# Routed experts over 208 tiles found on the chip from the counts, in place of all 384 tiles of the capacity

## The chip, the cores and the metric

The kernel runs on one core of a Trainium2 chip. The time is the device time of one execution in microseconds; the median of several executions is compared. TensorE is called PE here (PEld its weight loads), VectorE DVE, ScalarE ACT, GpSimd POOL and the queue engine SP.

## The reference, cut to what matters

A small language-model block on 8 sequences of 512 tokens with width 128: a convolutional tower of 8 layers, one differential attention, and a mixture of experts. Only the last is touched:

```python
E, K, F, D = 64, 6, 64, 128
C = int(N * K * 2.0 / E)                       # N = 4096 tokens, so C = 768 rows of capacity for each expert
topk_p, topk_i = top_k(softmax(x @ router_w.T + bias), K)
# the (token, expert) pairs in token order take slots 0, 1, 2, ... of their expert; from slot C on they are dropped
y[e, slot] = (silu(x[e, slot] @ w_gate[e].T) * (x[e, slot] @ w_up[e].T)) @ w_down[e].T
out[token] = x_in[token] + shared(x[token]) / 2 + sum over its kept experts of gate * y[e, slot]
```

The router's biases are spread, so that some experts get far more than C rows and many get few.

## The kernel before

**Three blocks, one after the other**: `tower`, `attention` and `experts`, each a block of instructions on all engines that ends for all of them before the next begins. Synchronisation is by counting semaphores written out by hand; each engine does its instructions in program order.

**tower.** SP loads the tokens and weights and, at L150 to L155, fills `rows_x` (the DRAM tensor `dispatched`, E x 768 rows of 128 floats) with zeros, in 48 blocks of 512 KB, beside the convolutions.

**attention.** A software pipeline of 10 time steps `t` with 4 groups `g` each, 40 steps (t, g), each with 16 units `u`. Stage M (row maxima, DVE) works on sequence t, X (exponentials, ACT) two groups behind it, T (output projection) and R (router) further behind. SP does one round trip a step for the maxima (`rows_stored`, `rows_loaded`). After the router, POOL scatters each kept row of a routed sequence into `rows_x` at slot e*768 + slot by indirect DMA (L1174). `sidx` holds these indices, `picked` the same plus one, 0 for a dropped pick. `Macc` holds for each partition and expert the sum of the masks so far. Only the first SPARSE = 6 of the 8 sequences go by slots; the last DENSE = 2 are computed densely, so as not to wait for their routing.

**experts, first stage.** Work goes by pairs of experts. SP loads for each pair p 2 x 6 tiles of 128 rows (`load_rows`, 768 KB), the pair's gate and up weights `wgu` and down weights `wdn` (`load_weights`), four pairs ahead. A unit v is half a pair: three tiles of each of the two experts, 64 units in all, whether the slots hold rows or not. For each unit:
- PE `turn` (L1651): six transposes of `rows` into PSUM `px`; ACT `take` (L1741): copies to `xT`
- PE `up` (L1626): gate and up for both experts, each expert on one half of the array's columns, into `pg` and `pu`
- ACT `gate` (L1747): silu of `pg` into `act_g`; DVE `hidden` (L1793): times `pu`, into `hid`
- PE `down` (L1636): three times 64x128 products for each expert, from the two halves of the rows of the array, expert j into bank `py` j
- DVE `leave` (L1802): two copies of `py` into `yt`; SP `leave` (L1571): after each pair, 768 KB of `yt` to `rows_y` (DRAM `expert_out`)

PE's order is turn(v+2), up(v+1), down(v). DVE does hidden(v+1), leave(v) and, for every second of the first 48 units, `shares` of one tile of tokens (L1812, L1816, L1819): the gate of each kept pick. POOL has nothing to do in this stage.

**experts, second stage.** PE runs the two dense sequences through all experts and the shared experts, in 66 steps (`dense_up`, L1690 and L1691, `down_dense`, L1699, `shared_up`, `shared_down`), with the gates spread over partitions by SP (`spread`). Meanwhile POOL, which has waited for every store of `rows_y` (`y_written`), fetches for each of 24 tiles of tokens its six expert rows by indirect DMA (L1914, `got<-expert_out,idx`), 144 in all, and DVE adds them up (`add_row`, L1848). SP stores the results.

## Time and profile before

| | |
|---|---|
| median of 3 runs | 1390.89 us (1390.37 to 1391.40) |
| the profiled execution | 1385.81 us, its span 1384.0 us |
| tower | 0 to 400 us |
| attention | 400 to 970 us |
| experts, first stage | 970 to 1178 us |
| experts, second stage | 1178 to 1384 us |
| PE, DVE, ACT, POOL busy over the span | 91%, 72%, 51%, 57% |
| TensorE's mean granted clock | 0.962 of full speed |

The page of the profile gives busy time for 40 equal slices; a table of windows gives it for chosen stretches. The chain of waits goes back from the last instruction to what released each step. PE's busy time is modelled from pipelined matmuls, so a full PE is not PE at its peak. An fp32 matmul shows as two instructions. Of an indirect DMA the profile shows its issue on POOL and the time from issue to landing.

### The profile page before, as it was taken

How to read it: one execution, taken by the hardware profiler on the slowest of the kernel's cores; microseconds unless marked ns; L12 is line 12 of the kernel's file. 1: busy time of each engine (PE TensorE's matmuls, PEld its weight loads, DVE VectorE, ACT ScalarE, POOL GpSimd, SP SyncE). 2: the span in 40 equal slices, each digit the busy share in tenths (PEclk: the TensorE clock that was granted, in tenths of full speed). 3: DMA queues.
4: the chain of work that ended last, by engine and by line, in shares of the span. 5: the costliest groups of instructions: out<-in, count | busy, mean ns of one | idle time of the engine just before them, and what ended most of it. 6: DMA issues, size and time to landing. Idle time of an engine off the chain costs nothing. (4 is left out here: it accounts for less than half of the span.)

```text
span 1384.0 us, 26337 instructions
## 1 busy us (share of the span) xinstructions
PE 1253.4 (91%) x8116; PEld 756.4 (55%) x8116; DVE 1001.3 (72%) x2235; ACT 709.6 (51%) x1426; POOL 783.3 (57%) x895
## 2 busy tenths in 40 slices
PE   6999999999927999899999998983899999999994
PEld 5999999999912333333333332332555555444442
DVE  6677777777628889898989897963477764677775
ACT  3655555555523777676767776671444444222221
POOL 2988888888725134877778786461000000677774
PEclk9999999999967999999999999996899999999997
DMA  7970000000043432516151514000788887567797
GB/s 203 406 312 1 0 0 0 0 0 0 1 105 78 96 93 60 143 43 150 45 141 34 134 50 112 10 9 0 270 284 285 282 286 246 171 188 185 192 168 94
DMA packets 98285, 168.79 MB, mean 122 GB/s; under 512 B 18607, under 2 KB 59958, under 8 KB 94998
## 3 DMA queue, kind: packets, MB, share of 16 engines
q1 hardware_dynamic: 88982, 152.17, 35.3%
q0 software_dynamic: 9216, 15.58, 6.8%
q8 instruction: 40, 0.66, 0.2%
q14 instruction: 47, 0.39, 0.1%
HBM read 95.97 MB, written 74.97 MB: 124 GB/s over the span
## 5 line engine op out<-in xcount | busy, mean ns | idle before, releaser
L1315 DVE TENSOR_REDUCE nm<-ps_m 128x1 f32<-128x512 f32 x512 | 339.1, 680 | 63.9 <-PE ps_m L855 60.7
L1044 ACT ACTIVATE ex<-ps_e 128x512 f32<-128x512 f32 x512 | 287.0, 598 | 129.2 <-PE ps_e L870 127.8
L1914 POOL DMA_INDIRECT got<-expert_out,idx x144 | 141.3, 981 | 260.0 <-DMA expert_out<-yt 216.5
L855 PE MATMUL ps_m<-stack 96*128 96x512 bf16 x512 | 198.8, 393 | 37.0 <-DMA stack<-parts_scratch 18.2
L870 PE MATMUL ps_e<-stack 98*128 98x512 bf16 x512 | 195.5, 384 | 9.0 <-ACT ex L1044 6.2
L1174 POOL DMA_INDIRECT dispatched<-R,sidx x144 | 142.1, 987 | 64.7 <-issue 46.0
L184 POOL TENSOR_TENSOR z_tower<-y_tower,rstd 128x512 f32<-128x512 f32 x128 | 133.1, 1040 | 56.5 <-DVE rstd L467 52.5
L855 PEld LDWEIGHTS ps_m<-stack 96*128 96x128 bf16 x512 | 51.5, 101 | 185.5 <-DVE nm L1315 131.9
L842 PE MATMUL ps_o<-ex,Vx 128*32 128x512 f32 x1024 | 138.9, 614 | 4.2 <-ACT OT L1050 3.4
L350 ACT ACTIVATE sq<-y_tower 128x512 f32<-128x512 f32 x128 | 80.8, 631 | 105.5 <-DVE y_tower L455 105.5
L455 DVE TENSOR_TENSOR y_tower<-y,both 128x512 f32<-128x512 f32 x128 | 88.3, 690 | 60.7 <-PE y L281 56.2
L462 DVE TENSOR_REDUCE sumsq<-sq 128x4 f32<-128x512 f32 x128 | 87.7, 685 | 37.3 <-ACT sq L350 37.3
L1773 ACT ACTIVATE act_g<-pg 128x512 f32<-128x512 f32 x66 | 39.4, 597 | 132.5 <-PE pg L1691 132.5
L870 PEld LDWEIGHTS ps_e<-stack 98*128 98x128 bf16 x512 | 49.8, 98 | 80.4 <-ACT ex L1044 61.8
L234 PE MATMUL t<-ident_t,z_tower 128*128 128x128 f32 x544 | 81.9, 274 | 5.0 <-DVE z_tower L445 2.6
L1793 DVE TENSOR_TENSOR hid<-pu,act_g 128x384 f32<-128x384 f32 x64 | 35.5, 555 | 70.3 <-ACT act_g L1747 70.2
L1741 ACT ACTIVATE xT<-px 128x384 f32<-128x384 f32 x128 | 56.1, 488 | 55.9 <-PE px L1651 55.7
L272 PE MATMUL y<-conv_w,pair 128*128 (+1 forms) x512 | 78.1, 275 | 0.0
L1636 PEld LDWEIGHTS py<-wdn,hid 64*128 64x128 f32 x768 | 47.8, 187 | 39.2 <-issue 39.2
L1864 DVE TENSOR_TENSOR hid<-hid,act_g 128x512 f32<-128x512 f32 x66 | 45.7, 692 | 30.7 <-ACT act_g L1773 30.7
L234 PEld LDWEIGHTS t<-ident_t,z_tower 128*128 128x128 f32 x544 | 64.1, 142 | 6.0 <-DVE z_tower L445 3.1
L272 PEld LDWEIGHTS y<-conv_w,pair 128*128 128x128 f32 x512 | 67.2, 192 | 0.0
(259 smaller groups left out, 2783.3 us busy)
## 6 DMA issues: line engine op xcount, KB each, us to landing
dispatched<-zrow SPq DMA_DIRECT2D x48, 512.0 KB, 5.7
rows<-dispatched SPq DMA_DIRECT2D x32, 768.0 KB, 5.2
expert_out<-yt SPq DMA_DIRECT2D x32, 768.0 KB, 3.8
gates_spread<-dense_gates SPq DMA_DIRECT2D x128, 128.0 KB
stack<-parts_scratch SPq DMA_DIRECT2D x32, 384.0 KB, 6.9
parts_scratch<-parts SPq DMA_DIRECT2D x30, 384.0 KB, 2.5
stack<-parts_scratch SPq DMA_DIRECT2D x32, 256.0 KB, 6.0
wgu<-in_experts_gu SPq DMA_DIRECT2D x64, 128.0 KB, 2.0
```

Of the source, the lines that this page charges most:

```text
L184: pool.tensor_tensor(z[:, c % RING], y[:, c % RING], rstd[:, c % RING, :].unsqueeze(2).to_broadcast([P, QT, D]), ALU.mult).then_inc(z_read ...
L234: last = pe_.transpose(dst[:, q * P:(q + 1) * P], src[:, q, :], ident[:])
L272: last = pe_.matmul(mid[:, h, :], pair[:, s, h * P:(h + 1) * P], W[:, layer, n, 1, :], start=True, stop=True)
L455: dve.tensor_tensor(y[:, c % RING].rearrange("p (e h) d -> p e (h d)", e=2), ps_y[c % 2][:].rearrange("p (e h) d -> p e (h d)", e=2), both ...
L462: dve.tensor_reduce(sumsq[:, c % RING, :], sq[:, c % 2, :].rearrange("p (q d) -> p q d", q=QT), AX.X, ALU.add).then_inc(sumsq_ready, 1)
L842: last = pe.matmul(ps_o[32 * j:32 * j + 32, :], Vx[p][:, c, 2 * gg + j % 2, :], ex[:, 4 * (c % 2) + j, :], start=(c == 0), stop=(c == QT - 1))
L855: pe.matmul(ps_m[M_BANK[u]][:], stack[par][2 * mp_][0:KT, h, q * P:(q + 1) * P], stack[par][2 * mp_ + 1][0:KT, h, :], start=True, stop=Tru ...
L870: pe.matmul(ps_e[u % 2][:], stack[p][2 * m_ + 1][0:KM, h, c * P:(c + 1) * P], stack[p][2 * m_][0:KM, h, :], start=True, stop=True).then_in ...
L1044: act.activation(ex[:, 4 * (c % 2) + u % 4, :], ps_e[u % 2][:], ACT.Exp, scale=float(HD) ** -0.5).then_inc(exp_done, 1)
L1174: pool.indirect_dma_start(dram["rows_x"], bass.IndirectOffsetOnAxis(ap=sidx[:, q, k:k + 1], axis=0), R[par][:, q, :], None, bounds_check=E ...
L1315: dve.tensor_reduce(nm[:, g % 2, u:u + 1], ps_m[M_BANK[u]][:], AX.X, ALU.max, negate=True).then_inc(max_ready, 1)
L1914: pool.indirect_dma_start(got[m % NG][:, k, :], None, dram["rows_y"], bass.IndirectOffsetOnAxis(ap=idx[:, m, k:k + 1], axis=0)).then_inc(g ...
```

## The change

The first stage of `experts` runs over 52 units of four tiles ("quads"), 208 tiles in all, in place of 64 units of six. 208 is the bound: 6 x 512 x 6 kept rows fill at most 144 tiles and 64 experts add at most one part tile each, rounded to a multiple of four. Which expert each of the 208 tiles belongs to, and where its rows lie, is found on the chip.

- **tower**: the zero fill covers `rows_y` too (75 more blocks of 512 KB). `rows_y` gets a spare region behind it, which takes what unused tiles write.
- **attention**, at step t = 8, g = 1, with `Macc` complete for the six sequences: PE sums `Macc` over partitions to counts for each expert, DVE compares them with 0, 128, ... to numbers of tiles (`ntiles`), PE takes running sums with `tri_f`, DVE compares tile numbers with them (`passed_by`), and PE turns this into `taken_by` (the expert of each of the 208 tiles) and, for `read_from` and `written_to`, the place of each chunk of four rows (2 KB). A tile past the last one used reads a clamped chunk, the last of `rows_x`, and writes to the spare region. The slots' base moves from e*768 + 1 to e*768 + 4.
- **weights**: all experts' gate and up weights (4 MB) and down weights (4 MB, on both halves of the partitions) are loaded once into the space of the attention's `stack` tiles, at steps (7, 2) and (8, 2), when their old use is over. `wgu` is gone; the dense stage reads its weights from the held ones and loads only `wdn`.
- **first stage**: POOL fetches each quad's 512 rows by an indirect DMA of 128 chunks of 2 KB (`fetch`, four quads ahead) and stores its results by another (`put_back`). DVE reads four experts' numbers into registers and copies their gate and up weights from the held ones into `gu` (`pick_gate_up`, two quads ahead); ACT does the same for the down weights into `dn` (`pick_down`, one ahead). `down` uses tiles of 64 rows by 32 columns, with all four tiles of a quad in one bank.
- loops of this stage are written out, not `Fori`; `X`, `rows`, `xT`, `got` and others share memory by `carve`.

```diff
 ZROWS = 8
+CHUNK = 4
+LANE = P // CHUNK
+QUADS = -(-((SPARSE * S * TOPK + E * (P - 1)) // P) // 4)
+TILES = 4 * QUADS
...
             sp.wait_ge(zeros_ready, 1).then_inc(sp_passed, 1)
-            filled = rows_x.rearrange("(a p r) c -> a p (r c)", p=P, r=ZROWS)
-            with sp.Fori(0, E * CAP // (P * ZROWS)) as i:
-                sp.dma_start(filled[i], zrow[:]).then_inc(zeros_written, 16)
+            for filled in (rows_x, rows_y):
+                count = filled.shape[0] // (P * ZROWS)
+                filled = filled.rearrange("(a p r) c -> a p (r c)", p=P, r=ZROWS)
+                with sp.Fori(0, count) as i:
+                    sp.dma_start(filled[i], zrow[:]).then_inc(zeros_written, 16)
...
@@ attention, SP
+                if (t, g) == (B - 1, 2):
+                    sp.wait_ge(smm_done, 4 * UNITS * (B - 1))
+                    for w in range(2):
+                        sp.dma_start(gate_up[:, w], io["experts_gu"][:, w]).then_inc(weights_in[0], 16)
+                if (t, g) == (B, 2):
+                    sp.wait_ge(smm_done, 4 * UNITS * B)
+                    for lane in range(2):
+                        sp.dma_start(downs[FF * lane:FF * lane + FF], io["experts_dn"]).then_inc(weights_in[1], 16)
...
@@ attention, PE
+                    if (t, g, u) == (B, 1, 8):
+                        pe.wait_ge(tiles_chain, 2)
+                        pe.matmul(ps_m[1][0:E, 0:1], tri_f[0:E, 0:E], ntiles, start=True, stop=True
+                                  ).then_inc(tiles_summed, 1)
...
@@ attention, DVE
+                        dve.tensor_scalar(passed_by, tiles[0:E, 6:6 + TILES], ends[:, 0:1], None, ALU.is_ge
+                                          ).then_inc(tiles_chain, 1)
...
+                        dve.tensor_scalar(taken_by, ps_m[0][0:1, 0:TILES], float(E - 1), None, ALU.min)
+                        dve.tensor_tensor(place, ps_m[2][:, 0:QUADS], tiles[:, 6 + TILES:6 + TILES + QUADS], ALU.add
+                                          ).then_inc(tiles_chain, 1)
+                        dve.wait_ge(tiles_chain, 7)
+                        dve.tensor_scalar(read_from, place, float(E * CAP // CHUNK - 1), None, ALU.min)
+                        dve.tensor_scalar(written_to, place, 1.0, None, ALU.add)
...
@@ experts, PE
+            def turn(v):
+                pe.wait_ge(rows_in[v % RING], 16 * (v // RING) + 16)
+                if v >= 2:
+                    pe.wait_ge(x_out, v - 1)
+                for n in range(CHUNK):
+                    last = pe.transpose(ps_x[v % 2][:, n * P:(n + 1) * P], rows[v % RING][:, n * D:(n + 1) * D], ident[:])
+                last.then_inc(x_turned, 1)
+
+            def up(v):
+                pe.wait_ge(x_out, v + 1)
+                pe.wait_ge(gu_picked, v + 1)
+                if v >= 2:
                     pe.wait_ge(hid_ready, v - 1)
                 for w, ps in enumerate((ps_g, ps_u)):
+                    for a in range(4):
+                        lane, pair = a % 2, a // 2
+                        last = pe.matmul(ps[v % 2][FF * lane:FF * lane + FF, pair * P:(pair + 1) * P],
+                                         gu[v % 2][:, a, FF * w:FF * w + FF], xT[v % 2][:, a * P:(a + 1) * P],
+                                         start=True, stop=True)
                 last.then_inc(gu_done, 1)
 
+            def down(v):
+                pe.wait_ge(hid_ready, v + 1)
+                pe.wait_ge(dn_picked, v + 1)
+                if v >= 2:
+                    pe.wait_ge(y_ready, v - 1)
+                for n in range(CHUNK):
+                    for a in range(4):
+                        lane, pair = a % 2, a // 2
+                        at = pair * P + n * LANE
+                        last = pe.matmul(ps_y[v % 2][LANE * a:LANE * a + LANE, n * D:(n + 1) * D],
+                                         hid[FF * lane:FF * lane + FF, v % 2, at:at + LANE],
+                                         dn[v % 2][FF * lane:FF * lane + FF, pair, :], start=True, stop=True)
                 last.then_inc(down_done, 1)
...
@@ experts, ACT
+            def pick_down(v):
+                _, taker = nc.values_load_multi_w_load_instructions(
+                    taken_by[0:1, 4 * v:4 * v + 4], engines=[mybir.EngineType.Activation], min_val=0, max_val=E - 1,
...
+                if v >= 2:
+                    act.wait_ge(down_done, v - 1)
+                for a in range(4):
+                    at = slice(FF * (a % 2), FF * (a % 2) + FF)
+                    last = act.activation(dn[v % 2][at, a // 2, :],
+                                          downs[at, bass.ds(taker[a], 1), :].rearrange("p a d -> p (a d)"), ACT.Copy)
+                last.then_inc(dn_picked, 1)
...
@@ experts, DVE
+            def pick_gate_up(v):
+                _, taker = nc.values_load_multi_w_load_instructions(
+                    taken_by[0:1, 4 * v:4 * v + 4], engines=[mybir.EngineType.DVE], min_val=0, max_val=E - 1,
...
+                if v >= 2:
+                    dve.wait_ge(gu_done, v - 1)
+                for a in range(4):
+                    last = dve.tensor_copy(gu[v % 2][:, a].rearrange("p (w f) -> p w f", w=2).unsqueeze(2),
+                                           gate_up[:, :, bass.ds(taker[a], 1), :])
+                last.then_inc(gu_picked, 1)
...
+            pick_gate_up(0)
+            pick_gate_up(1)
+            hidden(0)
+            for v in range(QUADS):
+                if v + 1 < QUADS:
+                    hidden(v + 1)
+                leave(v)
+                if v + 2 < QUADS:
+                    pick_gate_up(v + 2)
+                if v % 2 and v // 2 < SPARSE_TILES:
+                    shares(v // 2)
...
@@ experts, POOL
+            def fetch(v):
+                if v >= RING:
+                    pool.wait_ge(x_turned, v - RING + 1).then_inc(pool_passed, 1)
+                pool.indirect_dma_start(rows[v % RING], None, rows_x,
+                                        bass.IndirectOffsetOnAxis(ap=read_from[:, v:v + 1], axis=0)
+                                        ).then_inc(rows_in[v % RING], 16)
+
+            def put_back(v):
+                pool.wait_ge(y_ready, v + 1).then_inc(pool_passed, 1)
+                pool.indirect_dma_start(rows_y, bass.IndirectOffsetOnAxis(ap=written_to[:, v:v + 1], axis=0),
+                                        yt[v % AHEAD][:], None, bounds_check=E * CAP // CHUNK + TILES * LANE,
+                                        oob_is_err=False).then_inc(y_written[v % AHEAD], 16)
```

`taken_by`, `read_from` and `written_to` are in place before the experts' block begins. ACT does take(v+2), gate(v+1), pick_down(v+1) for each v; POOL does fetch(v+4), put_back(v). The second stage is as before but for its weights.

## Rows read from the trace of the kernel before

**Rows 1.** The page in 40 slices of 34.6 us

```profile
PE   6999999999927999899999998983899999999994
...
PEclk9999999999967999999999999996899999999997
...
GB/s 203 406 312 1 0 0 0 0 0 0 1 105 78 96 93 60 143 43 150 45 141 34 134 50 112 10 9 0 270 284 285 282 286 246 171 188 185 192 168 94
```

**Rows 2.** Windows: us, busy PE, PEld, DVE, ACT, POOL, clock, DMA, GB/s

```profile
975.00:1178.30 203.30, 201.92 (x1665) 120.92 (x1665) 130.47 (x262) 88.80 (x193) 0.00 (x0) 0.99 0.80 279
1178.30:1366.00 187.70, 185.94 (x470) 85.07 (x469) 129.82 (x267) 43.59 (x73) 139.26 (x142) 1.00 0.76 173
```

**Rows 3.** Chain of waits from 1050 to 1060 us: start, us, what

```profile
1051.48 0.87 PE py L1636 x12
1052.35 0.81 PE px L1651 x6
1053.16 0.80 PE pg L1626 x4
1053.95 0.65 PE pu L1626 x4
```

**Rows 4.** Chain of waits near the end

```profile
1366.46 0.94 POOL got L1914
1367.40 0.30 issue
1367.70 9.65 DMA got<-expert_out,idx
```

**Rows 5.** Timeline of PE in the attention

```profile
601.84 1.07 PE L842 MATMUL ps_o<-ex,Vx 128*32 128x512 f32 x8
...
608.90 1.12 PE L806 MATMUL psC<-zT,wproj 128*128 128x512 f32 x2 [0.17 <-ACT zT L986]
```

**Rows 6.** Timeline in the first stage: start, us, what

```profile
1050.34 0.55 DVE L1812 TENSOR_TENSOR same<-picks,picked 128x384 f32 x1
...
1051.73 0.55 DVE L1819 TENSOR_REDUCE share<-taken 128x384 f32 x1
...
1054.53 0.94 PE L1636 MATMUL py<-wdn,hid 64*128 64x128 f32 x12
1054.64 0.49 ACT L1747 ACTIVATE act_g<-pg 128x384 f32<-128x384 f32 x1 [0.91 <-PE pu L1626]
1055.17 0.56 DVE L1793 TENSOR_TENSOR hid<-pu,act_g 128x384 f32<-128x384 f32 x1 [1.49 <-ACT act_g L1747]
```

**Rows 7.** Instructions on act_g: duration ns minimum, median, maximum

```profile
L1773 ACT ACTIVATE act_g<-pg x66: 597/597/598, 1180.3 to 1362.5; 128x512 f32<-128x512 f32 x66
L1864 DVE TENSOR_TENSOR hid<-hid,act_g x66: 684/692/694, 1180.9 to 1364.3; 128x512 f32<-128x512 f32 x66
...
L1793 DVE TENSOR_TENSOR hid<-pu,act_g x64: 546/557/560, 981.3 to 1175.8; 128x384 f32<-128x384 f32 x64
```

**Rows 8.** SP's register instruction; a 4 KB load, us to landing

```profile
L1548 SPq MOVE wgu<-in_experts_gu x28: 29/29/29, 987.1 to 1155.3; - x28
...
gb<-in_L_tok_b SPq DMA_DIRECT2D x2, 4.0 KB, 1.7
```

**Rows 9.** Instructions on mask, and the cast of idx

```profile
L428 DVE TENSOR_SCALAR mask<-tok x8: 419/638/1307, 16.9 to 36.9; 128x512 f32<-128x512 int32 x8
...
L1787 DVE CAST idx<-picked x1: 183/183/183, 970.4 to 970.4; 128x192 int32<-128x192 f32 x1
```

**Rows 10.** Timeline of PE at the first stage's start

```profile
981.48 0.87 PE L1626 MATMUL pg<-xT,wgu 128*64 128x384 f32 x4
```

**Rows 11.** The page's queues, and tok's 256 KB load

```profile
q0 software_dynamic: 9216, 15.58, 6.8%
...
tok<-in_x SPq DMA_DIRECT2D x1, 256.0 KB, 3.7
```

**Rows 12.** A window in the tower during the zero fill

```profile
50.00:100.00 50.00, 50.00 (x451) 50.00 (x451) 34.73 (x68) 29.05 (x68) 42.97 (x50) 1.00 0.94 372
```

More of the change, by code:

```diff
@@ L553, in constant_loads, with attention @@
     return loads
-consts_count = 16 * 23
-def attention(nc, io, X, H2, Z2, picks, picked, dram, consts, consts_in, passed, over):
+consts_count = 16 * 24
+def attention(nc, io, X, H2, Z2, picks, picked, stacks, index, dram, consts, consts_in, weights_in, passed, over):
     with ExitStack() as ctx:
@@ L1465, with carve, held_weights, experts @@
 PAIRS = E // 2
-TILES = CAP // P
-HALF = TILES // 2
-COLS = HALF * P
 AHEAD = 4
-def experts(nc, io, H2, Z2, picks, picked, dram, ident, shw, shd, out, passed):
+ROWS_END = 6 * S
+def carve(X, start, *shapes):
+    flat, views = X[:].rearrange("p b e j -> p (b e j)"), []
+    for rows, width in shapes:
+        views.append(flat[0:rows, start:start + width])
+        start += width
+    return views
+def held_weights(stacks):
+    flat = stacks[:].rearrange("p b j h t -> p b (j h t)").bitcast(F32)
+    return (flat[:, 0].rearrange("p (w e f) -> p w e f", w=2, e=E),
+            flat[:, 1].rearrange("p (e d) -> p e d", e=E))
+def experts(nc, io, X, H2, Z2, picks, picked, stacks, index, dram, ident, shw, shd, weights_in, out, passed):
     with ExitStack() as ctx:
@@ L1618, in _ @@
         def _(pe):
-            def up(v, half, par):
-                pe.wait_ge(x_out, 2 * v + 2)
-                if not (isinstance(v, int) and v < 2):
+            def turn(v):
[5 more added lines that the diff above has]
+                last.then_inc(x_turned, 1)
@@ L1628, in up @@
                 last.then_inc(gu_done, 1)
-            def down(v, half, par):
+            def down(v):
                 pe.wait_ge(hid_ready, v + 1)
-                if not (isinstance(v, int) and v == 0):
-                    pe.wait_ge(y_ready, 2 * v)
-                for k in range(HALF):
-                    for j in range(2):
-                        last = pe.matmul(ps_y[j][:, k * P:(k + 1) * P],
-                                         hid[FF * j:FF * j + FF, half, k * P:(k + 1) * P],
-                                         wdn[par][FF * j:FF * j + FF, :], start=True, stop=True)
-                last.then_inc(down_done, 1)
@@ L1641, in turn @@
-            def turn(i, n):
-                v, half, par = UB * i + n, n % 2, (n // 2) % AHEAD
-                if half == 0:
-                    pe.wait_ge(rows_in[par], LOADS * (i + n // UB) + LOADS)
-                for j in range(2):
-                    m = 2 * v + j
-                    if not (isinstance(m, int) and m < 2):
-                        pe.wait_ge(x_out, m - 1)
-                    for k in range(HALF):
-                        last = pe.transpose(ps_x[j][:, k * P:(k + 1) * P],
-                                            rows[par][:, j, half * HALF + k, :], ident[:])
-                    last.then_inc(x_turned, 1)
+                pe.wait_ge(dn_picked, v + 1)
@@ L1751, in _ @@
                 act.activation(gT[:, bb, :], ps_y[bb][0:E, :], ACT.Copy).then_inc(gates_copied, 1)
-            take(0, 0)
-            take(1, 1)
-            gate(0, 0)
-            def body(i, last):
-                for n in range(UB):
-                    if n + 2 < UB or not last:
-                        take(UB * i + n + 2, n % 2)
-                    if n + 1 < UB or not last:
-                        gate(UB * i + n + 1, (n + 1) % 2)
-            with act.Fori(0, PAIRS // AHEAD - 1) as i:
-                body(i, False)
-            body(PAIRS // AHEAD - 1, True)
+            act.wait_ge(weights_in[1], 32)
+            take(0)
+            take(1)
+            gate(0)
+            pick_down(0)
+            for v in range(QUADS):
+                if v + 2 < QUADS:
+                    take(v + 2)
+                if v + 1 < QUADS:
+                    gate(v + 1)
+                    pick_down(v + 1)
             for n in range(STEPS):
@@ L1937, in build @@
         consts_in = ctx.enter_context(nc.semaphore("attention_consts_in"))
-        with nc.sbuf_tensor("X", [P, B, 2, PAIRED + 2], F32) as X:
-            over = tower(nc, io, X, dram["rows_x"], constant_loads(consts, io), consts_in, passed)
-            attention(nc, io, X, H2, Z2, picks, picked, dram, consts, consts_in, passed, over)
-        experts(nc, io, H2, Z2, picks, picked, dram, consts[0], consts[13], consts[14], out, passed)
+        X = ctx.enter_context(nc.sbuf_tensor("X", [P, B, 2, PAIRED + 2], F32))
+        if True:
+            over = tower(nc, io, X, dram["rows_x"], dram["rows_y"], constant_loads(consts, io), consts_in, passed)
+            stacks = ctx.enter_context(nc.sbuf_tensor("stacks", [P, 2, 4, HEADS, S], BF16))
+            index = carve(X, ROWS_END, [1, TILES], [P, QUADS], [P, QUADS])
+            weights_in = [ctx.enter_context(nc.semaphore(f"experts_{name}_in")) for name in ("gate_up", "down")]
+            attention(nc, io, X, H2, Z2, picks, picked, stacks, index, dram, consts, consts_in, weights_in, passed, over)
+            experts(nc, io, X, H2, Z2, picks, picked, stacks, index, dram, consts[0], consts[14], consts[15],
+                    weights_in, out, passed)
 def host_constants():
```

235 lines of the change are left out of this document (122 added, 113 removed).

## The prediction, made before the changed kernel was timed

> **What bounds it now.** I read the page first, then one table of windows for the two stages that the change splits. [rows 1] show where the time lies: PE is at nine tenths or more in most slices (counted from 0), and its clock is low only where PE is: slices 11 and 27, the seams of the three blocks (tower, attention, experts). The experts' block has two stages [rows 2]: from 975.0 to 1178.3 us the routed tiles, in which PE is busy 201.9 of 203.3 us, and from 1178.3 to 1366 the two dense batches, PE again full and POOL busy 139 of 188. The chain of waits inside the first stage is all PE [rows 3]: transposes 0.81, gate 0.80, up 0.65, down 0.87, so 3.13 us for a unit of six tiles, and 64 units are 200 us. In the same table DVE is busy 130 us and ACT 89: there is room beside PE, but DVE's is only a third.
>
> Behind the stage stands the gather: POOL waits for the last store of expert_out, then issues 144 indirect loads at 0.94 + 0.30 us, and the last of them landed 9.65 us after its issue [rows 4]. 144 x 1.25 us is 180, as long as PE's dense stage. So both run from the end of the first stage, and what this end moves, the kernel's end moves, one for one.
>
> **What goes.** 64 units of six tiles become 52 units ("quads") of four. Per quad PE turns 4 tiles, runs 16 passes for gate and up and 32 for down (an fp32 matmul is two instructions: the gate's two are x4 in [rows 3]). The rates are there: gate and up, 1.45 for four pairs of 384 columns (the two 64-column halves run together), so 0.36 a pair, 0.12 for 128 columns, and eight pairs 0.96. Down runs six pairs in 0.87, 0.145 each. The new down has tiles of 64 rows by 32 columns; I take it that four run at once, since ps_o's eight passes of 512 columns on 32-column tiles took 1.07 where two full-width passes took 1.12 [rows 5]. Eight groups of 0.145 are 1.16. Transposes: 0.81 x 4/6 = 0.54. PE's sum is 2.66 a quad, 138 us for 52, against 200. If PE stayed the bound, 62 us would go. It does not.
>
> **What comes, and where it lies.** Each quad's weights are now picked on the chip: DVE reads four registers from SBUF and makes four 128x128 copies into gu, ACT the same with four 64x128 copies into dn. The order is a ring: up(v+2) waits for pick(v+2) on DVE, which stands behind leave(v), which waits for down(v); and hidden(v+1) stands before leave(v) and waits for up(v+1) through the gate. I follow one turn from the first matmul of up:
>
> - gate may start at 0.96 + 0.11 = 1.1 (down began at 1054.53, the gate at 1054.64 [rows 6]). 256 columns on ACT: 0.49 at 384 there and 0.60 at 512 [rows 7] give 0.39. Ends 1.5.
> - hidden, 0.04 later (1055.13 to 1055.17), 256 columns from 0.555 and 0.692 [rows 7]: 0.42. Ends 1.95.
> - down starts at 0.96 and ends at 2.1; leave starts at 2.2 and copies 512 columns, 0.69 by the same row of hid. Ends 2.9.
> - the register load. No row shows one. Lower end: a register instruction on a queue, 0.03 each (MOVE, [rows 8]), so 0.1 for four, wholly under leave. Upper end: a small transfer from issue to landing, 1.7 us [rows 8]. A read over the memory path without a queue lies between; I take the middle, 0.9. It can be issued once leave has gone out, so it ends at 3.15, of which 0.25 sticks out past leave.
> - four copies. A 128x192 cast from SBUF took 0.183 [rows 9]; with one register operation ahead of each, 0.16 a copy, 0.65. Ends 3.8. Ends of the bound: 0.1 and 0.25 each.
> - 0.1 to the first matmul of up(v+2): **3.9 us a quad**.
>
> The shares (three operations, from 1050.34 to 1051.73 + 0.55 in [rows 6], 1.94 us) follow the picks of every second quad. They end at 5.74, the next hidden could start at 5.43, but its leave has to wait for down until 6.1 in any case: 0.06 a time, 1.5 us for 24. ACT's turn is 0.6 + 0.39 + 0.9 + 4 x 0.2 = 2.7 us, under 3.9; if its load took 1.7, 3.5, still hidden.
>
> The Trainium skill has a price for the load: "Runtime: NRT & Kernel Launch", section Instruction fetch mechanics, gives about 200 ns a register, read from HBM. By it the four cost 0.8, a quad 3.8 and the stage 5 us less than my sum; no row here shows one.
>
> The stage: the first transposes to the second up took 6.4 us (975.04 to 981.48; [rows 10]), on a slow clock and with an ACT table load, and I keep them; 50 turns of 3.9 are 195; shares 1.5; from the last up to the dense stage 2.1 + 1.15 = 3.2. Together 206.1 against 203.3: **+2.8 us**.
>
> The rest. The fetch and the put-back are POOL's: two indirect DMAs, 2 x 1.25 = 2.5 us a quad, under 3.9, rows requested four quads ahead. At the start the first fetch (0.94 to issue, [rows 4], and some 3.7 to land) takes the place of loads that also kept PE waiting, until 975.0: nothing. At the end the last put_back takes POOL 0.94 to issue, longer than SP's: +0.6. Tiles that hold nothing all fetch one clamped 2 KB piece. There are many: q0 moved 15.58 MB, of which 144 x 64 KB is the gather, so about 12,000 of 18,432 rows were kept, some 94 full tiles and at most 64 part ones of the 208. But a 256 KB load of tok, 128 times the same 2 KB, landed in 3.7 us [rows 11], hidden by the ring of four. The zero fill grows from 48 to 123 blocks of 512 KB, about 39 MB or 105 us more of DMA at 372 GB/s; in a window with the fill PE was busy 50.00 of 50 us [rows 12], so the tower is PE's, and it ends in slice 11, near 400 us [rows 1]: nothing. The 8.4 MB of held weights (22 us of DMA) come in attention steps (7,2) and (8,2), where DMA is nearly idle (slices 25 to 27 of [rows 1], by the attention's tail); the first stands on SP ahead of the next maxima round trip, which has most of a step (555 us over 40 of them, 14 each): 0 to 5, I take 0. The tile search adds three visits of PE and ten small DVE operations at step (8,1), where DVE no longer has row maxima to take; PE waits twice for DVE: +1. The dense stage loses 3.6 MB of wgu loads, but PE is its bound: 0.
>
> Sum: 2.8 + 0.6 + 1 = +4.4, 0.3%. The profiled execution's span of 1384.0 becomes 1388.4. It ran 1385.8 where the three timed runs have a median of 1390.9; carried over, 1395.3, and **1396** with 0.7 for the maxima round trip costed at nothing.
>
> **Rivals.**
>
> - *The load is short or runs early* (0.22). At 0.3 us it is under leave: a turn of 3.65; with copies of 0.1 as well, 3.4. The stage is then 12 to 25 us shorter than in my sum: 1371 to 1384. For it: leave holds the engine for 0.69 us, and nothing in the trace says that a register read has to wait for the engine. This is the other side, and a turn of 3.81 is the point from which it decides (50 x 0.09 is the 4.4 us).
> - *The picks take longer* (0.29). put_back(v) is released by the end of leave(v), as the picks are, and the next fetch follows at once. DVE's tensor_scalar on mask took 0.42 at least, and up to 1.31 while POOL ran a tensor_tensor [rows 9]. If POOL's 0.94 us of issue holds the copies off, a turn is 4.5 (put_back issues from 2.95 to 3.9, the copies behind it); with a load of 1.7, 4.7; both, 5.3. 1407 to 1465. Against it: descriptors may need the shared port only briefly; no plain copy of DVE stood beside an indirect DMA in this trace. The Trainium skill's "SBUF — State Buffer", Who interferes with whom, says a DVE copy in a two-port mode and GpSimd block each other fully; mask agrees with it for tensor_scalar (1.31 beside 0.42).
> - *Down's tiles take turns* (0.05). Lanes 0 and 1 use different rows of the array and now write one bank, py; before they wrote two. Sixteen groups instead of eight: leave 1.15 later, a turn of 5.0, +55: 1450. The Trainium skill's "TensorEngine Tiling (Array Packing)", Restrictions and Gotchas, says that different row tiles cannot access one PSUM bank at a time; only the run can show what it costs.
> - *The clock falls* (0.03). PE would be busy 2.65 of 3.9. In [rows 1] it was high in every slice with PE at eight tenths or more but one, 28, which begins cold, and low where PE was at two or three; at seven, slice 12, it was 0.7. At half clock up and down add 2.1: +50 if half the time.
> - *Empty tiles' fetches are late* (0.03). The last gathers, most of whose picks were dropped and read row 0, took 9.65 us to land [rows 4], in a slice that moved 94 GB/s [rows 1]; if a fetch had half of that, 256 KB would take 5.2 us, 1.3 over the turn, on some 23 empty quads: +30.
>
> That tiles are not skipped can't be: the 52 quads are fixed in the program.
>
> **How the numbers follow.** My case, a turn of 3.7 to 4.1, has 0.38: stage -7 to +13, so 1386 to 1406; of it 0.10 is faster, 0.08 within 0.2% and 0.20 slower. 0.2% (2.8 us) is about what a measurement of this kernel can tell from no change. Faster: 0.22 + 0.10 = 0.32; same 0.08; slower 0.60. The range takes in the short load and most of the long picks: 1374 to 1442.
>
> **What the profile after would show.** PE in the stage at about 65 to 70%, with a gap before each up that ends on DVE's gu; 3.9 us from one up to the next; leave starting as down ends; a gap of 0.2 to 0.3 between leave and the first pick; py's passes starting in groups of four; POOL near 50% busy. A gap of over 0.5 before the picks means the load; picks of 0.3 and more mean POOL; py in twos means the bank. PE at over 90% would make the ring itself wrong, and the time 1330.

## The result, and the profile after

The kernel with the change takes **1369.24 us** (median of four, 1368.35 to 1370.45) against 1390.84 for the kernel before, run beside it: a ratio of 0.9845, 95% interval 0.9828 to 0.9862. It is 1.55% faster, where 0.3% slower was forecast, and 4.8 us under the lower end of the range. The span of the profiled execution went from 1384.0 to 1366.5 us.

The page of the kernel after, in 40 slices (the answer to [rows 1]), and its windows of the two stages (columns as in [rows 2]; the second one runs from the gather's first issue to its last):

```profile
PE   6999999999936999999999898895577777999995
...
PEclk9999999999976999999999999998699999999997
```

```profile
974.80:1162.60 187.80, 142.59 (x2705) 111.38 (x2705) 122.50 (x375) 116.22 (x313) 99.01 (x101) 0.98 0.46 150
1167.80:1352.00 184.20, 181.99 (x465) 83.54 (x463) 129.21 (x269) 42.98 (x72) 140.62 (x144) 1.00 0.71 152
```

The first stage lasts 187.8 us where it lasted 203.3, and PE, full before, is busy 142.6 us of it (76%) at the high clock (2.4 GHz). PE lost 59 us of work, and the stage gave back a quarter of that; the rest became idle time. From the second stage's first matmul (1162.55 us, 1178.29 before) to the kernel's end 204.0 us pass where 205.7 passed. So the prediction's frame holds: the stage stopped being PE's and became a chain of waits. What has to be explained is its pace. One turn of it, from the timeline of the kernel after (start, us, what, and the idle time before it with what ended it, which the profile infers):

```profile
1044.73 0.66 PE L1692 MATMUL pg<-X,gate_up_picked 128*64 128x128 f32 x8 [0.85 <-ACT X L1789]
...
1045.75 1.08 PE L1706 MATMUL py<-down_picked,hid 64*32 64x128 f32 x32
1045.86 0.38 ACT L1797 ACTIVATE act_g<-pg 128x256 f32<-128x256 f32 x1 [1.19 <-PE pu L1692]
1046.27 0.42 DVE L1863 TENSOR_TENSOR hid<-pu,act_g 128x256 f32<-128x256 f32 x1
...
1046.32 1.27 ACT L1807 ACTIVATE down_picked<-stacks 64x128 f32 x4
...
1046.76 0.66 PE L1681 MATMUL px<-ident,X 128*128 128x128 f32 x4
1046.93 0.69 DVE L1870 COPY yt<-py 128x512 f32<-128x512 f32 x1 [0.23 <-PE py L1706]
1047.54 0.62 DVE L1855 COPY gate_up_picked<-stacks 128x128 f32 x4
1047.61 0.60 ACT L1789 ACTIVATE X<-px 128x512 f32<-128x512 f32 x1
...
1048.26 0.66 PE L1692 MATMUL pg<-X,gate_up_picked 128*64 128x128 f32 x8 [0.85 <-ACT X L1789]
```

Counted from the up at 1044.73: gate 1.13, hidden 1.54, leave 2.20, first pick 2.81, last pick's end 3.43, next up 3.53. The forecast had 1.1, 1.54, 2.2, 3.15, 3.8 and 3.9. Everything up to leave is as worked out. The gap of 0.2 to 0.3 us between leave and the first pick is absent: the pick begins 0.61 us after leave began, 0.08 before leave's end. The register loads can be seen by asking the trace for their lines (duration in ns, minimum, median, maximum; then first and last start), first VectorE's, then ScalarE's:

```profile
L1849 DVEq TENSOR_LOAD <-X x52: 338/344/601, 970.6 to 1157.3; - x52
...
L1855 DVE COPY gate_up_picked<-stacks x208: 216/221/240, 971.3 to 1158.3; 128x128 f32 x104
...
L1800 ACTq TENSOR_LOAD <-X x52: 304/308/517, 979.8 to 1159.7; - x52
```

Four registers take 0.34 us, not 0.9. DVEq is VectorE's queue: it goes out 0.01 us after leave starts and ends while leave has half its time to run.

The ends of the stage, from PE's timeline, and of the gather, from the chain (answers to [rows 10] and [rows 4]):

```profile
974.82 1.08 PE L1681 MATMUL px<-ident,X 128*128 128x128 f32 x4 [2.44 <-DMA X<-dispatched,X]
...
980.67 0.66 PE L1692 MATMUL pg<-X,gate_up_picked 128*64 128x128 f32 x8
...
1158.60 0.66 PE L1692 MATMUL pg<-X,gate_up_picked 128*64 128x128 f32 x8 [1.40 <-issue]
...
1162.55 1.12 PE L1739 MATMUL pu<-Z,shw 128*128 128x512 f32 x2
```

```profile
1351.69 0.30 issue
1351.99 7.91 DMA stacks<-expert_out,idx
```

From 980.67 to 1158.60 are 50 turns: 3.56 us each.

One thing in these rows is a trap. The profile says that each up was released by ScalarE's copy X (take, L1789), both in the timeline and in the waits from 985 to 1150 us (engine, line, what it waited for; us, times, longest):

```profile
ACT act_g L1797 <- PE pu L1692: 55.9, 47, 1.5
PEld pg L1692 <- ACT X L1789: 46.0, 43, 1.3
...
PE pg L1692 <- ACT X L1789: 37.0, 43, 1.1
...
DVE yt L1870 <- PE py L1706: 10.6, 45, 0.3
```

The chain of waits follows it, and goes through ScalarE's picks and take. But take ended 0.05 us before up and VectorE's last pick 0.10 before, and in the code up(v+1) needs take(v+1), which was done a turn earlier. So two theories went to the chip: **A**, the prediction's ring, up, gate, hidden, leave, picks on VectorE, up; and **B**, the chain's, up, gate, ScalarE's picks, take, up. Under A the load's price decides the result only by what sticks out from under leave; under B VectorE's part never mattered and the prediction was wrong at its root.

### The profile page after: what moved, and what is told of

It reads as the page before. It is cut to its first block and busy times, and to the rows that moved or that the text cites. A ratio compares the mean times of both kernels' runs of the same rounds, so it can differ in the third digit from the quotient of the medians.

```text
span 1366.5 us, 28866 instructions
## 1 busy us (share of the span) xinstructions
PE 1195.6 (87%) x9169; PEld 748.2 (55%) x9169; DVE 996.9 (73%) x2365; ACT 736.7 (54%) x1546; POOL 887.3 (65%) x999
## 5 line engine op out<-in xcount | busy, mean ns | idle before, releaser
L875 PE MATMUL ps_m<-stacks 96*128 96x512 bf16 x512 | 199.5, 395 | 37.1 <-DVE nm L1352 17.4
L890 PE MATMUL ps_e<-stacks 98*128 98x512 bf16 x512 | 195.1, 383 | 8.2 <-ACT ex L1081 5.7
L2000 POOL DMA_INDIRECT stacks<-expert_out,idx x144 | 141.6, 983 | 46.1 <-issue 43.0
L875 PEld LDWEIGHTS ps_m<-stacks 96*128 96x128 bf16 x512 | 51.7, 102 | 185.5 <-DVE nm L1352 132.4
L1981 POOL DMA_INDIRECT expert_out<-yt,X x52 | 53.0, 1019 | 74.5 <-DVE yt L1870 71.9
L890 PEld LDWEIGHTS ps_e<-stacks 98*128 98x128 bf16 x512 | 49.7, 98 | 78.2 <-ACT ex L1081 58.8
L1692 PE MATMUL pg<-X,gate_up_picked 128*64 128x128 f32 x416 | 34.7, 285 | 42.3 <-ACT X L1789 38.7
L1807 ACT ACTIVATE down_picked<-stacks 64x128 f32 x208 | 64.1, 308 | 5.8 <-issue 0.3
```

Source lines behind the costliest of these rows:

```text
L875: pe.matmul(ps_m[M_BANK[u]][:], stack[par][2 * mp_][0:KT, h, q * P:(q + 1) * P], stack[par][2 * mp_ + 1][0:KT, h, :], start=True, stop=Tru ...
L890: pe.matmul(ps_e[u % 2][:], stack[p][2 * m_ + 1][0:KM, h, c * P:(c + 1) * P], stack[p][2 * m_][0:KM, h, :], start=True, stop=True).then_in ...
L1692: last = pe.matmul(ps[v % 2][FF * lane:FF * lane + FF, pair * P:(pair + 1) * P], gu[v % 2][:, a, FF * w:FF * w + FF], xT[v % 2][:, a * P:( ...
L1807: last = act.activation(dn[v % 2][at, a // 2, :], downs[at, bass.ds(taker[a], 1), :].rearrange("p a d -> p (a d)"), ACT.Copy)
L2000: pool.indirect_dma_start(got[m % NG][:, k, :], None, dram["rows_y"], bass.IndirectOffsetOnAxis(ap=idx[:, m, k:k + 1], axis=0)).then_inc(g ...
```

## The experiments

All start from the kernel after; swap_fetch has the edit of picks_first as well, and swap_split those of both. "Turn" is the distance from one up to the next, mean of the 51 (median in brackets where they differ). Ratios are to the kernel before, run in the same session on the same chip. dve_load4 and act_load4 turned out to be the kernel after once more, and gave 0.9883 and 0.9890 where it had given 0.9845, so ratios of different sessions can differ by 0.005 without a cause in the kernel.

| run | turn, us | median, us | ratio (95%) |
|---|---|---|---|
| the change | 3.55 | 1369.2 | 0.9845 (0.9828 to 0.9862) |
| dve_load4 | 3.54 | 1371.2 | 0.9883 (0.9859 to 0.9906) |
| act_load4 | 3.55 | 1372.7 | 0.9890 (0.9869 to 0.9910) |
| static_gu | 3.53 | 1371.7 | 0.9885 (0.9864 to 0.9906) |
| picks_first | 3.42 (3.21) | 1365.0 | 0.9838 (0.9816 to 0.9861) |
| dve_loads_used | 8.23 (8.39) | 1609.8 | 1.1593 (1.1563 to 1.1623) |
| act_loads_used | 4.28 | 1414.1 | 1.0193 (1.0163 to 1.0222) |
| swap_fetch | 3.03 | 1345.4 | 0.9683 (0.9645 to 0.9720) |
| swap_split | 2.93 | 1339.1 | 0.9645 (0.9613 to 0.9677) |
| loads_aligned | 5.06 (4.55) | 1451.3 | 1.0449 (1.0392 to 1.0506) |
| loads_single | 4.51 (4.41) | 1419.4 | 1.0220 (1.0191 to 1.0248) |
| one_pick | 3.28 | 1355.6 | 0.9756 (0.9736 to 0.9775) |
| act_one_pick | 3.54 | 1370.6 | 0.9867 (0.9848 to 0.9885) |

**dve_load4 and act_load4: three more loads that never ran.**

```diff
-                _, taker = nc.values_load_multi_w_load_instructions(...)
+                for _ in range(4):
+                    _, taker = nc.values_load_multi_w_load_instructions(...)
```

> VectorE's register load for the picks is issued four times in place of once in every turn; the four copies use the registers of the last. In the trace after the change one such load took 0.34 us and lay wholly under leave. Theory A (the ring of a turn runs over VectorE: up 1.1, gate 0.38, hidden 0.42, leave beside the load 0.61, four picks 0.62, up): the three further loads have no cover, 3 x 0.34 = 1.0 us a turn, over 50 turns +51 us, about 1421 us. Theory B (the chain of waits taken at its word, up waits for ScalarE's take): VectorE has time left, no change to +10 us, 1369 to 1379. If loads queue up behind each other without waiting (only the last one's result is waited for), A gives less, 0.2 us each, +30 us.

> The same three further register loads, on ScalarE ahead of its four copies of the down weights (0.31 us each in the trace after the change). Theory A: ScalarE ends its take over 1.1 us before the next gate is due, so 0.93 us more a turn is covered: no change, 1367 to 1373. Theory B (up is held by ScalarE's take, which follows these copies): 0.93 us a turn, +46 us, about 1415.

Neither tested anything. The row of the loads in dve_load4's trace still has 52 of them:

```profile
L1850 DVEq TENSOR_LOAD <-X x52: 340/343/601, 970.6 to 1157.4; - x52
```

A load whose registers nobody reads was left out when the program was compiled. The two serve as the kernel after, measured again.

**static_gu: no load on VectorE at all.**

```diff
-                _, taker = nc.values_load_multi_w_load_instructions(...)
...
-                                           gate_up[:, :, bass.ds(taker[a], 1), :])
+                                           gate_up[:, :, (4 * v + a) % E:(4 * v + a) % E + 1, :])
```

> VectorE's register load is left out and the four copies of gate and up weights read fixed experts (so these tiles are computed with other experts' weights); the copies' number and size stay. Theory A with the load under leave: the first copy can start when leave ends and no sooner, 0 to 0.06 us a turn, so 1366 to 1370. The prediction's price of the load (0.9 us, of which 0.25 sticks out) would give -12 us, 1357; a load that isn't covered at all -17 us, 1352.

The ratio is that of the two no-change kernels, within 0.0005. In the timeline of this kernel on VectorE the first pick still begins 0.61 us after leave:

```profile
1047.95 0.69 DVE L1867 COPY yt<-py 128x512 f32<-128x512 f32 x1 [0.23 <-PE py L1706]
1048.56 0.62 DVE L1852 COPY gate_up_picked<-stacks 128x128 f32<-128x128 f32 x4
```

So the register load costs nothing in the kernel after: this settles that step. The one trace of it is that the turns of 3.8 us, three in the kernel after, are absent here in the middle of the stage. In two of the three the load took its 0.34 us, and one of the picks behind it started 0.38 us after the one before it, not 0.13.

**picks_first: leave out of the ring.**

```diff
-                leave(v)
                 if v + 2 < QUADS:
                     pick_gate_up(v + 2)
+                leave(v)
```

> On VectorE the picks for the quad after next are put ahead of leave; nothing else. Theory A: the ring loses leave (0.69) on turns without shares: up 1.1, gate to 1.5, hidden to 1.92, load under hidden, first pick about 2.05, last about 2.7, next up at 2.8 against 3.5. On every other turn the three operations of shares (1.75) now follow leave and hold the next hidden by some 0.75 us, so that turn stays at 3.5. Mean 3.18, -0.36 x 50 = -18 us, about 1351. Theory B (ScalarE's loop sets the turn): no change, 1367 to 1372.

With not one instruction of ScalarE changed, turns of 2.80 us appear, just the 2.8 expected under A. B is out: its ring, with the picks and the take of ScalarE, was the same as before. But the mean fell by 0.13 us only. The waits of this kernel from 985 to 1150 us name what came instead:

```profile
PEld px L1681 <- DMA X<-dispatched,X: 40.4, 36, 2.8
...
PE px L1681 <- DMA X<-dispatched,X: 30.5, 32, 2.6
```

In the kernel after, PE px had waited 1.0 us for rows. POOL issues put_back and fetch in a fixed order, so each fetch stood behind a wait for the leave of an earlier quad; with a turn of 2.8 us the rows came late.

**swap_fetch: the fetch one quad earlier in POOL's order.**

```diff
-            for v in range(RING):
+            for v in range(RING + 1):
                 fetch(v)
             for v in range(QUADS):
-                if v + RING < QUADS:
-                    fetch(v + RING)
+                if v + RING + 1 < QUADS:
+                    fetch(v + RING + 1)
                 put_back(v)
```

> Picks ahead of leave, and POOL issues the fetch of a quad's rows one quad earlier (quad v+5 ahead of put_back of quad v, in place of v+4); ring of row buffers as before. In the kernel with the picks ahead of leave alone, the transposes px waited 30.5 us between 985 and 1150 for the rows' transfer (1.0 us in the kernel after the change), and the mean turn was 3.42 where 3.18 was expected. If that wait is what took the rest: turns of 2.8 and, where the three operations of shares follow leave, 3.5, mean 3.18, some 12 us under the 1365 of picks_first, about 1353. If POOL's own issues are the bound (its two issues and what lies around them took about 2.9 us a turn there), the mean turn stays over 3.0 all the same and the time between 1350 and 1360. If the transfers themselves are late whatever their issue: no gain, 1365.

The row wait is gone, the turns alternate between 2.90 and 3.11, mean 3.03, and the kernel is another 1.6% faster, more than expected: the three operations of shares hold the turns that have them back by 0.2 us, not by 0.7.

**swap_split: shares spread as well.** This version beats both kernels.

```diff
-                if v % 2 and v // 2 < SPARSE_TILES:
-                    shares(v // 2)
+                for i in range(3 * SPARSE_TILES * v // QUADS, 3 * SPARSE_TILES * (v + 1) // QUADS):
+                    share_step(i)
```

> The kernel before this one, and in addition the 72 operations of shares are spread evenly over the 52 quads (one or two behind each leave) in place of three behind every other leave. VectorE then has 0.42 + 0.62 + 0.69 + 1.4 x 0.55 = 2.5 us of work a turn. Expected: mean turn 2.9 to 3.0 (POOL 2.9; two operations behind leave hold the next hidden by 0.3 us on 4 turns in 10), 50 x 0.6 = 30 us under the kernel after the change, about 1340; if POOL is the bound already, no better than swap_fetch.

1339.1 us, 3.6% under the kernel before and 2.0 to 2.5% under the change, by the ratios of the two sessions. The turn is steady at 2.9. POOL and VectorE in its timeline:

```profile
1046.63 1.03 POOL L1984 DMA_INDIRECT expert_out<-yt,X  x1 [0.61 <-issue]
1046.77 0.42 DVE L1863 TENSOR_TENSOR hid<-pu,act_g 128x256 f32<-128x256 f32 x1
...
1047.27 0.77 DVE L1855 COPY gate_up_picked<-stacks 128x128 f32 x4
...
1047.96 0.98 POOL L1978 DMA_INDIRECT X<-dispatched,X  x1 [0.30 <-issue]
...
1048.14 0.66 PE L1692 MATMUL pg<-X,gate_up_picked 128*64 128x128 f32 x8 [0.24 <-issue]
```

POOL's own round is 1.03 + 0.30 + 0.98 + 0.61 = 2.92 us, with no wait for anyone in it. The ring's round is 2.92 too (last pick ends 1048.04, up 1048.14), of which the picks take 0.77 where they took 0.62. Which of the two holds the other isn't told by these rows; PE, busy 124 of 135 us from 985 to 1120, is close behind.

**dve_loads_used: four loads that are used.**

```diff
+                takers = [nc.values_load_multi_w_load_instructions(taken_by[0:1, at:at + 4], ...)[1]
+                    for at in ([4 * v - n for n in range(4)] if v else [0] * 4)]
...
-                                           gate_up[:, :, bass.ds(taker[a], 1), :])
+                                           gate_up[:, :, bass.ds(takers[3 - a][3 if v else a], 1), :])
```

> VectorE issues four register loads (four overlapping windows of the list of experts) ahead of the four copies of a quad, and each copy takes its register from another of them, so that none is dropped by the compiler; all else is as after the change. Theory A (the ring of a turn runs over VectorE, and one load of 0.34 us just fits under leave): three further loads at 0.34 each come on top, +1.0 us a turn, +51 us, about 1421; if a further load costs less than the first because they follow each other, not under 0.1 each, +15. Theory B (up waits for ScalarE's take, as the chain has it): up to 0.1 us a turn from VectorE's slack, then no more; 1369 to 1375.

240 us more, not 51. The loads' row, VectorE's and PE's timeline, and a window:

```profile
L1849 DVEq TENSOR_LOAD <-X x208: 342/962/1861, 970.5 to 1395.7; - x104
```

```profile
1050.13 0.69 DVE L1871 COPY yt<-py 128x512 f32<-128x512 f32 x1 [1.05 <-PE py L1706]
1053.89 0.23 DVE L1856 COPY gate_up_picked<-stacks 128x128 f32 x1 [3.07 <-issue]
```

```profile
1046.23 1.12 PE L1692 MATMUL pg<-X,gate_up_picked 128*64 128x128 f32 x8 [3.75 <-issue]
...
1048.13 1.93 PE L1706 MATMUL py<-down_picked,hid 64*32 64x128 f32 x32
```

```profile
1080.00:1200.00 120.00, 67.27 (x760) 51.78 (x764) 37.49 (x110) 31.48 (x86) 27.82 (x28) 0.63 0.19 65
```

The four loads behind one leave took 0.35, 0.97, 0.96 and 1.22 us. The first pick came 3.76 us after leave's start in place of 0.61, so 3.15 more. In such a turn PE stands idle for long stretches (3.75 us ahead of up), its granted clock fell to a mean of 0.63, and up and down took 1.9 us each, near the lower level (1.2 GHz): leave begins 3.9 us after up in place of 2.2. 3.54 + 3.15 + 1.7 = 8.39, the median turn (the one shown is 8.74, as its second pick started 0.48 us after the first and not 0.13). A's ring accounts for all of it, at other prices; B has no place for it.

**act_loads_used: the same on ScalarE** (the same edit, in pick_down).

> The same four loads on ScalarE ahead of its four copies of the down weights. The turns of 2.77 us that the kernel with the picks ahead of leave has, with ScalarE's work unchanged, speak against theory B. Theory A: ScalarE has over 1.1 us a turn left, three further loads of 0.31 us are covered: 1367 to 1374. Theory B: +0.93 us a turn, +46 us, 1415.

The time is B's number, 1414 for 1415, and for another reason. Its loads took 0.31, 1.23, 0.91 and 0.91 us (medians by place) where 0.31 each was assumed, 3.4 us in all, and ScalarE's own round (loads, copies, take, gate) became 4.28 us and the bound: the gate comes 2.4 us after up (1043.32 to 1045.72), where it came 1.13 after it. Its timeline shows that up doesn't follow take even so:

```profile
1045.23 0.60 ACT L1789 ACTIVATE X<-px 128x512 f32<-128x512 f32 x1
1045.72 0.38 ACT L1797 ACTIVATE act_g<-pg 128x256 f32<-128x256 f32 x1
...
1047.07 0.62 DVE L1856 COPY gate_up_picked<-stacks 128x128 f32 x4
...
1047.80 0.66 PE L1692 MATMUL pg<-X,gate_up_picked 128*64 128x128 f32 x8 [0.83 <-issue]
```

Take ended at 1045.83, up began at 1047.80, and VectorE's last pick ended 0.11 before it.

**loads_aligned and loads_single: why 0.96.** In the two runs above the loads differed from the kernel's in three ways: they followed each other, their windows overlapped, and three of the four began inside a group of four numbers.

```diff
+                    for at in [4 * ((v + 13 * n) % QUADS) for n in range(4)]]      # loads_aligned: four numbers each
+                    for at in range(4 * v, 4 * v + 4)]                             # loads_single: one number each
```

> VectorE issues four register loads a quad of four numbers each, as in the run with four overlapping windows (first load 0.35 us, the three behind it 0.96, 0.96 and 1.22), but every one begins at the first of a quad's four numbers (those of three other quads besides its own, so three of four tiles are computed with other experts' weights). Two readings of the 0.96: a load behind another load waits for it (then the same here: 0.35, 0.96, 0.96, 1.2, a turn over 6.5 us, over 1550 us in all), or the windows that begin one, two and three numbers earlier are slower to read (then four times 0.35, +1.05 us a turn on theory A, about 1421). Theory B is out of it since turns of 2.9 us were had with ScalarE's work unchanged.

> Four register loads of one number each, at the quad's four numbers one behind the other, all else as after the change. If a load behind another waits: 0.35, then 0.9 or more for each of three, over 6.4 us a turn, over 1520 us. If the length and place of what is read decide: four loads of 0.34 or less, a turn of 4.2 to 4.6 us, 1400 to 1425.

The row of the loads, first of loads_aligned, then of loads_single:

```profile
L1849 DVEq TENSOR_LOAD <-X x208: 337/341/599, 968.1 to 1232.1; - x104
```

```profile
L1849 DVEq TENSOR_LOAD <-X x208: 299/309/554, 973.8 to 1209.8; - x104
```

Following each other costs nothing; it is where the window begins. Four numbers from a multiple of four take 0.34, one number 0.31, four from another place 0.91 to 1.23. Nor is it that the windows overlap: the first quad of dve_loads_used and of act_loads_used reads the same four numbers, from number 0 on, four times, and the three repeats took 0.34 to 0.35 and 0.31 us.

And this is the clean test of A. In loads_aligned the first pick starts 0.15 us after the last load's end. By that, one load of 0.34 would let it start 0.51 after leave's start (an estimate), 0.10 ahead of the 0.61 at which it does start. So three loads more should add 3 x 0.37 - 0.10 = 1.01 us a turn, and 3 x 0.33 - 0.10 = 0.9 with single numbers; the turns at full clock are 4.54 in loads_aligned and 4.41 in loads_single, 1.00 and 0.87 over 3.54. loads_single came to 1419 us as expected. loads_aligned is 30 us over, because in part of its stage the clock was lower:

```profile
1010.00:1050.00 40.00, 28.03 (x398) 21.41 (x398) 17.87 (x54) 17.11 (x47) 15.12 (x15) 0.76 0.30 100
...
1200.00:1230.00 30.00, 17.29 (x332) 13.68 (x336) 15.94 (x49) 13.86 (x38) 12.51 (x12) 1.00 0.33 110
```

**one_pick and act_one_pick: three copies fewer on one engine.**

```diff
-                for a in range(4):
+                for a in range(4 if v < 2 else 1):
```

> From the third quad on VectorE copies the gate and up weights of the first of a quad's four tiles only (the other three tiles are computed with what their place in the buffer holds). Register load, waits and all else as after the change. Theory A: the copies follow each other 0.133 us apart, three fewer bring the ring from 3.54 to 3.14 us, 50 x 0.40 = 20 us, 1350. Theory B (ScalarE's take holds up): nothing, 1370.

> The same on ScalarE: from the third quad on it copies the down weights of the first of a quad's four tiles only. Theory A: ScalarE waits for the next up anyway, no change, 1367 to 1373. Theory B: its copies are in the ring, three of them 0.32 us each, 0.96 us a turn less, up to -48 us, about 1323 or where the next bound stops it.

On ScalarE nothing moved (3.54 us a turn), on VectorE the turn fell by 0.27. It should have been 0.40: here the load took longer, and the pick began 0.75 after leave's start in place of 0.61: again 0.15 behind the load's end.

```profile
L1849 DVEq TENSOR_LOAD <-X x52: 347/583/605, 971.8 to 1145.6; - x52
```

Why the same load takes 0.34 in one kernel and 0.58 (median) in this one isn't shown.

## Why the prediction was wrong

**The step that failed is the price of the register load**, "the register load. No row shows one ... I take the middle, 0.9": it is 0.34 us. The forecast had 0.25 of it sticking out past leave; static_gu shows that nothing sticks out. With it goes the start of the copies: they begin 0.08 before leave's end, not after it, and take 0.62 where 0.65 was put. 0.25 + 0.08 + 0.03 is the whole difference of the turn, 3.9 to 3.53. The mean of the 50 turns is 3.56, as a few are longer (three of 3.8), so 17.1 us went by the turns and 1.5 by the shares, 18.6 in all. A load of 0.9 us would even have cost more than was put: with the 0.15 us from its end to the first pick that loads_aligned and one_pick show, it would stick out by 0.46 (an estimate), not by 0.25. The rival "the load is short or runs early" had this mechanism and, with its turn of 3.4 to 3.65, the measured one, at a chance of 0.22, though its time, 1371 to 1384, was still 2 us over; the argument for it (leave holds the engine, nothing makes a register read wait for the engine) was the one that could be made from the trace, and choosing a midpoint between 0.1 and 1.7 us set it aside. The break-even turn of 3.81 stood in the text: the sign of the result hung on a term for which there was no row.

The load can cost 0.9 us, as it turned out: 0.91 to 1.23 when the four numbers don't begin at a multiple of four. Here they do. The Trainium skill's "Runtime: NRT & Kernel Launch", Instruction fetch mechanics, gives some 200 ns a register. By it four would be 0.8 (an estimate), over twice the 0.34 that this kernel's loads from SBUF took. The 0.96 of the windows that begin elsewhere is nearer to it.

**Where the 21.9 us lie**, by the profiled spans (1388.4 forecast, 1366.5 found): turns -18.6; from the first transposes to the second up 5.85 for 6.4; from the last up to the dense stage 3.95 for 3.2; attention and tile search +0.28 for +1; the first rows 0.5 us sooner after that (974.82 - 970.47 for 975.04 - 970.19), where nothing was put; the last put_back -0.25 for +0.6; the gather's 144 issues 0.3 longer; and the last gather landed in 7.91 us where it took 9.65 [rows 4], -1.7 that the forecast didn't have. That is 21.9. For the gather's 1.7 no run was made; it stays open.

The times, 1396 and 1369.2, are 26.8 apart. The other 4.9 come from carrying the span over to a time: the forecast added 6.9 us, of which 5.1 are what the one profiled execution of the kernel before lay under its median, and the profiled execution after lay only 0.9 under its own, so 2.7 was due; and the 0.7 put for the maxima round trip didn't show. They are as much as the result lies under the range, 4.8 us; the load's price is the larger part of the error.

**What held.** PE's work of a quad: 142.6 us busy in the stage, 138 worked out. (Its share is 76% where 65 to 70 was forecast, as the turn is shorter.) The ring itself and each of its steps to leave, to 0.03 us. Shares almost fit: 3.54 on turns with them, 3.53 on those without. The stage's end (-15.7) moved the kernel's end (-16.0 at the gather's first issue, -15.7 at its last). The zero fill, the held weights and the first fetch cost nothing that shows.

**The other rivals.**

- *Picks held by POOL.* Right as a mechanism and too dear as priced. In the kernel after, no pick is slowed (216 to 240 ns over all 208), because put_back starts 0.9 us after leave's end and the picks are over by then. In swap_split, where they meet, picks take up to 449 ns:

```profile
L1855 DVE COPY gate_up_picked<-stacks x208: 206/227/449, 974.0 to 1129.7; 128x128 f32 x104
```

  The held ones are those that start 0.6 to 0.9 us after POOL's issue began; they end within 0.15 us of its end. Copies that start in its first half us run undisturbed, as in loads_aligned:

```profile
1214.45 1.01 POOL L1982 DMA_INDIRECT expert_out<-yt,X  x1 [2.25 <-DVE yt L1871]
1214.46 0.65 DVE L1856 COPY gate_up_picked<-stacks 128x128 f32 x4 [0.94 <-issue]
```

  By the Trainium skill's "SBUF — State Buffer", Who interferes with whom, a VectorE copy in a two-port mode and a GpSimd instruction exclude each other for the whole instruction. That the picks run in such a mode is an estimate: hidden's 256 columns took 0.42 and leave's 512 took 0.69, at which rate 128 would take 0.29, and a pick took 0.22. Here the measurement differs: only the last 0.2 to 0.4 us of an issue of 1.0 held a copy back, 0.15 us a turn in swap_split, not 0.94.
- *Down's tiles take turns in one bank.* No: 32 passes took 1.08 us (1.16 was worked out). In the trace they start in fours, 0.11 us from one four to the next; by twos the 16 groups of 0.145 would be 2.3 us. That the tiles of both halves of the rows write one bank cost no time here.
- *The clock falls.* Not in this kernel: 1.00 from 985 to 1150 us, with PE 76% busy. It did fall in dve_loads_used (0.63, with turns of 8.4 us), in part of loads_aligned (0.76) and for less in loads_single (0.89 from 1050 to 1080 us), where it added 1.7 us to a turn of dve_loads_used and some 30 us to the whole of loads_aligned.
- *Empty tiles' fetches late.* PE waited 1.0 us in all for rows, and the turns are as long at the stage's end as at its middle. It became true of all fetches once the turn was short (picks_first).

## What to carry to other kernels

Find the ring that will set the pace, then ask for each of its terms whether a row stands behind it; where one has none and the sign hangs on it, the forecast is a coin, and a term that another instruction of the same engine covers should be priced at what sticks out. Read the releaser of a wait as "came last", not as "was needed": two events 0.05 us apart were confused in 43 waits, and the code or a move of one instruction decided. When a stage stops being one engine's, its gain is in the order of instructions on the others: one swap, one earlier fetch and an even spread of other work took 28 to 34 us more, where the change had taken 22.

## What was not expected of the hardware

- A register load of four numbers from SBUF takes 0.34 us on VectorE and 0.31 on ScalarE, runs under the engine's instruction ahead of it, and takes 0.91 to 1.23 when its window does not begin at a multiple of four numbers. Loads of four behind each other start 0.37 us apart, loads of one number 0.33 to 0.35.
- Consecutive VectorE copies overlap: 0.22 us each, 0.133 to 0.135 apart, and a pick starts 0.08 us before the end of leave.
- An indirect DMA's issue on POOL (1.0 us) holds a VectorE copy from SBUF to SBUF back only in its last part; leave (0.68) and hidden (0.42), which read a PSUM tile, took no longer beside it.
- A put_back is issued 0.9 us after the end of the leave that it waits for, and POOL's round for one put_back and one fetch is 2.92 us where the issues alone are 2.0.
